# Graph attention with layer norm on eight cores: q's first products by halves, six homes for the transposed probabilities, and new orders on the helper engines

**Profile.** How to read it: one execution, slowest core, us unless ns; L and a number is a source line. 1 busy time by engine, 2 the same in 40 slices (tenths; PEclk the granted TensorE clock), 3 DMA queues, 4 the chain that set the end, 5 groups by cost and what they waited for, 6 DMA issues and landing times.

```text
span 116.9 us, 3382 instructions; the slowest of 8 cores (114.0 to 116.9 us)
## 1 busy us (share of the span) xinstructions
PE 108.6 (93%) x1444; PEld 86.7 (74%) x1444; DVE 77.1 (66%) x113; ACT 64.7 (55%) x107; POOL 49.7 (42%) x59
## 2 busy tenths in 40 slices
PE   7399999999999999999999999999999999899910
PEld 5155788888878888888888788878888787688900
DVE  0171785690887989994843998879977994406551
ACT  4222613736900059368166069946698669946961
POOL 1000000000000298699997099648993960152330
PEclk9999999999999999999999999999999999999998
DMA  2799999782000047994021023200124113420425
GB/s 73 166 261 276 328 265 352 179 246 104 0 1 6 6 86 107 294 391 116 0 67 28 0 53 77 63 0 6 34 62 117 65 34 86 149 102 2 179 90 179
DMA packets 9183, 13.60 MB, mean 116 GB/s; under 512 B 1360, under 2 KB 3920, under 8 KB 9168
## 3 DMA queue, kind: packets, MB, share of 16 engines
q1 hardware_dynamic: 8736, 12.99, 38.7%
q10 hardware_dynamic: 432, 0.39, 1.0%
HBM read 9.18 MB, written 2.10 MB: 96 GB/s over the span
## 4 chain that ended last, share of the span: by engine, by line
PE 79%; DMA 5%; ACT 5%; SPq 4%; issue 2%; POOL 1%; DVE 1%; POOLq 0%; ACTq 0%
PE ps_r L798 13%; PE ps_r L799 12%; PE ps_r L800 12%; PE ps_s L878 5%; PE ps_r L914 4%; SPq L271 4%; PE ps_r L915 4%; PE ps_r L918 4%; PE ps_r L897 4%; DMA x_raw<-in_xT 4%; PE ps_r L813 3%; PE ps_r L818 3%; PE ps_s L813 3%; PE ps_r L823 3%; PE ps_s L823 2%; PE ps_s L818 2%
## 5 line engine op out<-in xcount | busy, mean ns | idle before, releaser
L342 POOL TENSOR_TENSOR x_raw<-x_raw,row_max 128x1024 f32<-128x1024 f32 x8 | 15.6, 1962 | 43.6 <-DVE row_max L639 43.6
L464 ACT COPY w_stage<-w_stage 32x512 f32<-32x512 f32 x32 | 19.7, 617 | 3.8 <-PE ps_r L897 2.0
L349 POOL TENSOR_TENSOR x_raw<-x_raw,row_inv 128x1024 f32<-128x1024 f32 x8 | 15.2, 1912 | 1.6 <-DVE row_inv L645 1.6
L454 ACT ACTIVATE x_raw<-x_raw 128x1024 f32<-128x1024 f32 x8 | 8.5, 1059 | 10.6 <-POOL x_raw L342 10.5
L914 PE MATMUL ps_r<-wo_hi,oT_hi 128*128 128x512 f32 (+1 forms) x36 | 13.2, 373 | 0.0
L915 PE MATMUL ps_r<-wo_lo,oT_hi 128*128 128x512 f32 (+1 forms) x36 | 12.9, 366 | 0.0
L798 PE MATMUL ps_r<-wv_hi,x_hi 128*128 128x512 f32 x32 | 12.9, 403 | 0.0
L799 PE MATMUL ps_r<-wv_lo,x_hi 128*128 128x512 f32 x32 | 12.5, 390 | 0.0
L800 PE MATMUL ps_r<-wv_hi,x_lo 128*128 128x512 f32 x32 | 12.4, 389 | 0.0
L633 DVE TENSOR_TENSOR x_raw<-ps_s,no_edge 128x1024 f32<-128x1024 f32 x8 | 9.4, 1212 | 2.8 <-PE ps_s L878 2.8
L643 DVE TENSOR_REDUCE row_sum<-x_raw 128x16 f32<-128x1024 f32 x8 | 9.6, 1203 | 1.7 <-ACT x_raw L454 1.7
(11 more groups left out here) (84 smaller groups left out, 222.8 us busy)
## 6 DMA issues: line engine op xcount, KB each, us to landing
resid<-in_x SPq DMA_DIRECT2D x4, 512.0 KB, 8.9
w_stage<-w_stage SPq DMA_DIRECT2D x32, 64.0 KB, 2.1
x_raw<-in_xT SPq DMA_DIRECT2D x7, 256.0 KB, 8.2
out<-resid SPq DMA_DIRECT2D x7, 256.0 KB, 2.2
w_stage<-in_Wk SPq DMA_DIRECT2D x4, 256.0 KB, 8.1
w_stage<-in_Wv SPq DMA_DIRECT2D x4, 256.0 KB, 7.0
x_raw<-in_Wo SPq DMA_DIRECT2D x4, 256.0 KB, 6.3
w_stage<-in_Wq SPq DMA_DIRECT2D x3, 256.0 KB, 8.3
```

The source lines that it names most:

```text
L342: nc.gpsimd.tensor_tensor(scores[p % SB], scores[p % SB], row_max[:, p % SB, :].unsqueeze(2).to_broadcast([P, HEADS, NODES]), ALU.subtract ...
L349: nc.gpsimd.tensor_tensor(scores[p % SB], scores[p % SB], row_inv[:, p % SB, :].unsqueeze(2).to_broadcast([P, HEADS, NODES]), ALU.mult).th ...
L464: nc.scalar.copy(probsT[p % 2][quadrant(b, h), h], blocksT[p % 2][quadrant(b, h), h]).then_inc(diag_copied, 1)
```

**Old kernel.**

| | before |
|---|---|
| time, median of 3 runs | 118.8 us (118.42 to 119.34) |
| the profiled execution: its time, and the span of its slowest core | 118.77 us, 116.9 us (core 5) |
| spans of cores 0 to 7 | 116.8, 116.6, 116.5, 114.6, 116.5, 116.9, 116.4, 114.0 us |
| busy: TensorE, VectorE, ScalarE, GpSimd | 93%, 66%, 55%, 42% of the span |
| chain of waits: TensorE, DMA, ScalarE, the DMA queue's own | 79%, 5%, 5%, 4% |

**Reference program.**

```python
q = heads(x @ Wq + bq); k = heads(x @ Wk + bk); v = heads(x @ Wv + bv)   # 16 heads of 32
scores = jnp.einsum('bhqd,bhkd->bhqk', q, k) * scale
scores = jnp.where(mask[:, None] == 0, -jnp.inf, scores)
attn = jax.nn.softmax(scores, axis=-1)
out = jnp.einsum('bhqk,bhkd->bhqd', attn, v)
out = out.transpose(0, 2, 1, 3).reshape(b, s, D_MODEL) @ Wo + bo
x = _layernorm(x + out, axis=-1)
```

**Modification.**

1. q's first chunk is done by `first_q_chunk`: each half of the tokens (256 columns) by each half of the weight, hi by hi and then hi by lo, two thin dummies instead of three among them; then the four products of w_lo over all 512 tokens. VectorE makes the pieces in the same order (`first_pieces`). The warm-up has 10 dummies, not 9.
2. The transposed probabilities have six homes: four more in qT's and kT's first group, which are free once the scores of the first group are done.
3. ScalarE, VectorE, GpSimd and the queue of stores take their steps in another order; nothing is computed otherwise.

```diff
--- before.py
+++ after.py
@@ -32,7 +32,7 @@
     OB = 2
     BANKS = 4
     LAST = PAIRS - 1
-    WARM_UP = 9
+    WARM_UP = 10
     WARM_UP_COLS = 104
     RAMP_COLS = 160
     HALF = D // 2
@@ -96,7 +96,13 @@
 
 
         blocksT = [stage_half(0, k) for k in range(2)]
-        probsT = [stage_half(1, k) for k in range(2)]
+
+
+        def first_group_halves(of):
+            flat = of[:, 0].rearrange("p c n -> p (c n)").rearrange("p (t s j q) -> p t s j q", t=2, s=2, j=HEADS)
+            return [flat[:, k] for k in range(2)]
+
+        probsT = [stage_half(1, k) for k in range(2)] + first_group_halves(qT) + first_group_halves(kT)
 
 
         def score_buffers(g):
@@ -190,6 +196,10 @@
 
             return g * CH + c + HG
 
+        def x_lo_count(g, c):
+
+            return g * CH + c + HG
+
         def tokens(p):
             return slice(p % GP * P, (p % GP + 1) * P)
 
@@ -212,6 +222,16 @@
         def probsT_landed(p):
 
             return 16 * 4 * (p // 2 + 1)
+
+        def probsT_of(p):
+            return probsT[p % len(probsT)]
+
+        def probsT_free(engine, p):
+
+            if p >= len(probsT):
+                engine.wait_ge(attended, p - len(probsT) + 1)
+            elif p >= 2:
+                engine.wait_ge(scores_done, GP)
 
         def quadrant(b, h):
             return slice(b * NODES + h * DH, b * NODES + (h + 1) * DH)
@@ -264,11 +284,11 @@
             def transpose_across(p):
 
                 sp.wait_ge(blocksT_ready, p + 1)
-                wait(sp, attended, p - 1)
+                probsT_free(sp, p)
                 for b in range(2):
                     for kh in range(2):
                         qh = 1 - kh
-                        sp.dma_start(probsT[p % 2][quadrant(b, kh), qh], blocksT[p % 2][quadrant(b, qh), kh]
+                        sp.dma_start(probsT_of(p)[quadrant(b, kh), qh], blocksT[p % 2][quadrant(b, qh), kh]
                                      ).then_inc(probsT_in[p % 2], 16)
 
             def store(p):
@@ -300,7 +320,7 @@
             for c in range(CH):
                 sp.wait_ge(w_lo_ready["q"], c + 1)
                 load_weight("v", Wv, c)
-            sp.wait_ge(x_lo_ready, CH)
+            sp.wait_ge(x_lo_ready, x_lo_count(0, CH - 1))
             for c in range(CH):
                 load_weight("o", Wo, c)
             sp.wait_ge(biasesT_ready, 1)
@@ -321,8 +341,8 @@
             transpose_across(2)
             transpose_across(3)
             transpose_across(4)
+            store(0)
             transpose_across(5)
-            store(0)
             transpose_across(6)
             transpose_across(7)
             store(1)
@@ -383,35 +403,35 @@
             divide(0)
             shift(2)
             add_output_bias(0)
+            shift(3)
             divide(1)
-            shift(3)
             add_output_bias(1)
             divide(2)
             add_output_bias(2)
             add_output_bias(3)
-            add_output_bias(4)
             divide(3)
             shift(4)
+            add_output_bias(4)
+            add_output_bias(5)
             shift(5)
-            add_output_bias(5)
+            divide(4)
             add_output_bias(6)
-            add_output_bias(7)
             negate_mean(0)
+            divide(5)
+            negate_mean(1)
+            shift(6)
             inverse_deviation(0)
-            negate_mean(1)
-            divide(4)
-            divide(5)
-            shift(6)
             inverse_deviation(1)
             shift(7)
-            negate_mean(2)
             divide(6)
             divide(7)
+            negate_mean(2)
             negate_mean(3)
             inverse_deviation(2)
             inverse_deviation(3)
             negate_mean(4)
             inverse_deviation(4)
+            add_output_bias(7)
             negate_mean(5)
             inverse_deviation(5)
             negate_mean(6)
@@ -458,10 +478,10 @@
                 if p == 0:
                     act.wait_ge(w_lo_ready["k"], CH)
                 act.wait_ge(blocksT_ready, p + 1)
-                wait(act, attended, p - 1)
+                probsT_free(act, p)
                 for b in range(2):
                     for h in range(2):
-                        nc.scalar.copy(probsT[p % 2][quadrant(b, h), h], blocksT[p % 2][quadrant(b, h), h]
+                        nc.scalar.copy(probsT_of(p)[quadrant(b, h), h], blocksT[p % 2][quadrant(b, h), h]
                                        ).then_inc(diag_copied, 1)
 
             def attention_hi(p):
@@ -505,70 +525,70 @@
                 act.dma_start(staged["q"][:, 0, cols], Wq[0:P, cols]).then_inc(w_part_in("q", 0, i), 16)
             split_hi_first_chunk()
             weight_hi("k", 0)
-            weight_hi("k", 1)
             split_hi(0, 1)
             split_hi(0, 2)
+            weight_hi("k", 1)
+            split_hi(0, 3)
             weight_hi("k", 2)
-            split_hi(0, 3)
             split_hi(1, 0)
             weight_hi("k", 3)
+            split_hi(1, 1)
+            split_hi(1, 2)
             weight_hi("v", 0)
-            split_hi(1, 1)
+            q_to_sbuf(0)
+            split_hi(1, 3)
             weight_hi("v", 1)
-            split_hi(1, 2)
             weight_hi("v", 2)
-            split_hi(1, 3)
+            q_to_sbuf(1)
             weight_hi("o", 0)
-            weight_hi("v", 3)
-            q_to_sbuf(0)
-            q_to_sbuf(1)
-            weight_hi("o", 1)
             q_to_sbuf(2)
             q_to_sbuf(3)
+            k_to_sbuf(4)
+            weight_hi("o", 1)
             weight_hi("o", 2)
             weight_hi("o", 3)
+            weight_hi("v", 3)
             exponential(0)
-            k_to_sbuf(4)
+            k_to_sbuf(5)
             q_to_sbuf(4)
             exponential(1)
-            k_to_sbuf(5)
             q_to_sbuf(5)
+            exponential(2)
             q_to_sbuf(6)
-            exponential(2)
             k_to_sbuf(6)
+            exponential(3)
             copy_diagonal(0)
-            exponential(3)
             k_to_sbuf(7)
             q_to_sbuf(7)
             copy_diagonal(1)
             attention_hi(0)
             attention_hi(1)
+            exponential(4)
             copy_diagonal(2)
-            exponential(4)
+            exponential(5)
             copy_diagonal(3)
-            exponential(5)
             sum_squares(0)
             attention_hi(2)
             attention_hi(3)
             sum_squares(1)
             copy_diagonal(4)
+            exponential(6)
             normalise(0)
-            exponential(6)
             normalise(1)
             exponential(7)
-            sum_squares(2)
             copy_diagonal(5)
             copy_diagonal(6)
+            copy_diagonal(7)
             attention_hi(4)
             attention_hi(5)
-            copy_diagonal(7)
+            sum_squares(2)
             sum_squares(3)
             normalise(2)
+            normalise(3)
             attention_hi(6)
+            attention_hi(7)
             sum_squares(4)
-            attention_hi(7)
             sum_squares(5)
-            normalise(3)
             normalise(4)
             bring_in_square_root()
             sum_squares(6)
@@ -595,6 +615,17 @@
                 nc.vector.tensor_tensor(x_lo[:, g, c, :], x_raw[:, g, c, :], x_hi[:, g, c, :].bitcast(F32),
                                         ALU.subtract).then_inc(x_lo_ready, 1)
 
+            def first_pieces():
+
+                for i, cols in enumerate(in_parts("q", 0)):
+                    ts = slice(i * HOST_GN, (i + 1) * HOST_GN)
+                    dve.wait_ge(w_part_in("q", 0, i), 16)
+                    nc.vector.tensor_copy(w_hi["q"][:, 0, cols], staged["q"][:, 0, cols]).then_inc(w_hi_ready["q"], 1)
+                    dve.wait_ge(x_hi_ready, i + 1)
+                    nc.vector.tensor_tensor(x_lo[:, 0, 0, ts], x_raw[:, 0, 0, ts], x_hi[:, 0, 0, ts].bitcast(F32),
+                                            ALU.subtract).then_inc(x_lo_ready, 1)
+                weight_lo("q", 0)
+
             def mark_missing_edges():
                 dve.wait_ge(adj_in, 16)
                 nc.vector.tensor_scalar(no_edge[:], adj_sb, 0, NEG, ALU.is_equal,
@@ -624,7 +655,7 @@
             def mask_scores(p):
                 if p == 0:
                     dve.wait_ge(no_edge_ready, 1)
-                    dve.wait_ge(x_lo_ready, GROUPS * CH)
+                    dve.wait_ge(x_lo_ready, x_lo_count(GROUPS - 1, CH - 1))
                 if p == 2:
                     dve.wait_ge(w_lo_ready["o"], CH)
                 dve.wait_ge(scores_done, group_end(p))
@@ -695,83 +726,81 @@
                 nc.vector.tensor_scalar(resid[:, LAST, cols], resid[:, LAST, cols], mean_var[:, 0:1],
                                         rstd[:, LAST:], ALU.subtract, ALU.mult).then_inc(last_normed, 1)
 
-            weight_hi("q", 0)
-            weight_lo("q", 0)
-            split_lo(0, 0)
+            first_pieces()
             weight_lo("k", 0)
+            split_lo(0, 1)
```

(109 more changed lines are left out.)

**Effect.** Change in run time: -1.1%.

| | before | after |
|---|---|---|
| time, median | 118.84 us | 117.91 us |
| ratio after to before | | 0.9886 (0.9843 to 0.9928) |
| the profiled execution: its time, its slowest core's span | 118.77 us, 116.9 us | 117.88 us, 116.0 us |
| TensorE's last product ends (slowest core) | 111.48 us | 108.18 us |
| ScalarE starts the last deviation | 113.45 us | 112.56 us |

The change is faster by 1.1% by the ratio; the two medians stand 0.93 us, or 0.8%, apart. The last product ends 3.30 us sooner, but the span is only 0.9 us shorter. In some executions one die ran at a lower clock, and their times are left out of every comparison here, so that the bias alone put back and the new head alone have one time each, without an interval, and are read from core 5, on the die that kept its clock.

What follows compares the result with a forecast made beforehand. The prediction took TensorE to bound the kernel where the change acts first. From 118.8 us it took 2.0 us for the head and 0.4 us for the six homes, giving 116.4 us, range 114.8 to 118.3 us.

Steps and rivals of the forecast that it cites:

- The head: Start of the kernel, q's first products: 1.4 us less 0.3 plus 0.3 plus 0.6, a gain of 2.0 us.
- The early rise of TensorE's rate: At the head: TensorE leaves half rate before about 10.3 us; worth up to 2.9 us, put at 0.6 us.
- The start by halves and the dummy fewer: q's first product at about 4.4 us: 1.4 us gained, 0.3 us lost waiting for weight, 0.3 us for the dummy.
- the work behind the head lets the gain through: From 5.8 us on TensorE has hardly a gap, so what the head saves moves everything behind it.
- The transfer ahead of the attention of pairs 6 and 7: At attend(6), a 2.01 us wait for a transposed block's transfer falls away with six homes: 0.4 us gained.
- the other orders "give nothing by themselves": The other new orders keep GpSimd and ScalarE from holding back the gain, and add no gain themselves.
- The strongest way to the other side: Gap and fewer dummies hold one core's rise back, VectorE's order makes TensorE wait: 120.3 us; slower by over 1%: 0.08.

Runs made afterwards that it cites:

- the bias alone put back: The changed kernel with only GpSimd's bias of the last pair moved to its idle time behind negate_mean(3): 117.12 us, one time, ratio 0.977.
- the new head alone: The kernel before with q's first chunk by halves, two thin dummies and ten warm-up dummies; two homes and old orders kept: 116.67 us, one time, ratio 0.974.
- two steps of that tail put back: The changed kernel with GpSimd's last-pair bias behind negate_mean(3) and ScalarE's sum_squares(4) ahead of attention_hi(7): 115.56 us, ratio 0.9621.
- the squares alone put back: The changed kernel with only ScalarE's sum_squares(4) put back ahead of attention_hi(7): 115.90 us, ratio 0.9679.

**Why the prediction was right in its range, and the step of it that failed.**

The forecast was 116.4 us, in a range from 114.8 to 118.3; measured were 117.91 us, 1.1% faster (ratio 0.9886, 0.9843 to 0.9928). The direction and the range held, and the size was off: 2.4 us were forecast, and the median moved by 0.9. That the range held is in part luck: the head gave 0.8 us more than its term, which hid a third of a loss of 2.4 us that the forecast did not have.

The main cause of the outcome is a gain on TensorE, most of it lost again behind it. Up to TensorE's last product the change gained 3.30 us (it ended at 108.18 us and not at 111.48, on the slowest core of either profile). Then the new order of the tail lost 2.41 us: from VectorE's last add to ScalarE's last deviation it took 4.34 us and not 1.93. The remainder is the 0.9 us by which the span is shorter (116.0 and not 116.9 us). With two steps of that tail put back and nothing else changed, it took 1.23 us, and the kernel 115.56 us, ratio 0.9621 (0.9578 to 0.9664).

- **The head, forecast at 2.0 us: the mechanism was right, the term was too small.** The head is what TensorE does before k's first product, which started 2.78 us sooner. The early rise of TensorE's rate was put at 0.6 us, for fear that not every core would get it. It was worth about 1.9 us: with a warm-up of 14 dummy matmuls instead of 9, and nothing else changed, the kernel before took 117.36 us (ratio 0.9794, 0.9759 to 0.9829), and k's first product started 2.07 us sooner, of which q's earlier start is only 0.18. The start by halves and the dummy fewer, put at 1.4 less 0.3 plus 0.3 us, brought about 0.7 together, by difference. The Trainium skill, "TensorE: Matmul & The Clock Gate", section "Part 1: The HAM clock gate (the "warmup" mystery)", says that the throttled state is the default and that activity releases it. By that rule the trace agrees: on core 5, with the idle time after the warm-up of 1.80 us, four products took 2.08 us, and without it 1.20 us. But the forecast gave core 7's early rise to its shorter idle time, and that reading does not hold. Core 2 of the same execution had the same warm-up, waited the same 0.91 us and started at the same 4.95 us, and its four products took 2.08 us where core 7's took 1.20. What set them apart stays open; with the gap filled by 14 dummies all eight cores had the full rate by the end of these four products.
- **That the work behind the head lets the gain through: right in the main.** The kernel before with the new head alone took 116.67 us, one time, ratio 0.974, with its old tail at 1.94 us. But a core that starts very early waits later: there core 5 had k's first product 3.80 us sooner and its last add 2.38 us sooner, and TensorE waited 1.1 us of it for the hi part of x's second chunk.
- **The transfer ahead of the attention of pairs 6 and 7, forecast at 0.4 us: right as far as the trace shows.** TensorE's gain grew from 2.78 us at k's first product to 3.30 us at its end, 0.52 us more, and after the change it no longer waits there. The forecast said that TensorE stood still about 0.7 us there; the trace has a wait of 0.36 us there, and the attention of the two pairs took 0.57 us longer with it than after the change (2.01 us and not 1.44). Other cores differ: core 3, whose k starts at 9.35 and 9.42 us, has its last add 0.93 us sooner, which homes and orders brought together, and no run gave the kernel before six homes alone. But the six homes (buffers) of the transposed probabilities are worth much more inside the new order than this sum says. With the two steps of the tail put back and only two homes, the kernel took 119.25 us, ratio 0.998 (0.9936 to 1.0025), against 115.56 us with six: ScalarE, which in the new order copies the diagonals of pairs 5 to 7 in one go, waited for a free home, and TensorE stood still for 2.36 us. The homes pay for an order that needs them.
- **That the other orders "give nothing by themselves": this step failed.** The orders of ScalarE and GpSimd were passed over as neutral, and two of their steps took more away than the head's miss gave: the tail grew by 2.41 us. ScalarE's squares of pair 4 had been put behind attention_hi(7), its step that takes pair 7's attention from TensorE; that step waits for an output block that TensorE finishes at 102.6 us, and minus their mean was ready at 99.22 us. GpSimd, which waits for these squares, had been given the last pair's bias (1.30 us) behind them and ahead of minus the mean of pair 5. So the squares of pair 5 began at 106.75 us, and behind them in ScalarE's list stood a normalise, a table load of 1.28 us, more squares, two normalises and the last deviation. With the squares alone put back the kernel took 115.90 us (ratio 0.9679, 0.9602 to 0.9757), with the bias alone 117.12 us, one time (ratio 0.977). The remaining moves did help: with these two put back the tail took 1.23 us, 0.70 us less than before the change. The Trainium skill, "TensorE: Matmul & The Clock Gate", section "Architectural detail: the array is 16× 32×32, not 1× 128×128", says that ScalarE takes its instructions strictly in order. The trace agrees: for 2.41 us ScalarE stood at attention_hi(7) with ready squares behind it.
- **The strongest way to the other side, a rise held back on one core and VectorE's new order making TensorE wait: not on the slowest core of this profile, but elsewhere.** There TensorE waited for no engine from 6.4 us to its end, and the loss came from ScalarE and GpSimd, which the forecast did not name on that side. With the squares alone put back, two cores kept the lower rate until about 9.4 us, and their spans were 114.7 us against 112.7 to 113.2 us of the others. With both steps put back, TensorE of the slowest core waited 0.67 us for a weight's lo part and 0.83 us for a part of k, both from VectorE, and its span was 113.7 us against 112.6 to 113.2 us. No core had both; the 3.9 us that lie between the forecast and its 120.3 us for this way came in no run.

The rows of the kernel before could have told it. There the squares of pair 4 stood ahead of attention_hi(7), and the last deviation started 0.8 us after the variance was ready (at 112.65 us); there was no slack left on this list for a step to be moved behind such a wait.

**What to carry to other kernels.**

An engine whose work ends the kernel needs its list checked step by step once TensorE gets faster: a step that is ready must not stand behind one that waits for TensorE, and a filler (here a bias that ran at 90.06 us when put back, 17.5 us before the add that needs it) belongs where its engine stands still, not between two links of a chain. Price two such moves together, as one can hide the other: 2.98 and 1.26 us alone, 3.11 us together. And before an early start is bought by cutting products into pieces, try to fill the gap with dummies; here that alone gave 2.1%, more than the whole change as it stood.

**What the runs showed of the hardware.**

**The rate after idle time.** A fall can come later than the idle time. On core 1 of the kernel before, TensorE was idle from about 4.0 to 5.7 us; the stretches behind it:

```profile
core 1: us, PE busy (x), PEclk, DMA share, GB/s
4.00:5.70 1.70, 0.06 (x2) 1.00 0.69 185
5.70:7.40 1.70, 1.58 (x7) 1.00 0.86 186
7.40:10.30 2.90, 2.90 (x7) 0.54 0.94 272
```

The first four products ran at the full rate (1.19 us), and then the clock fell to half, though the engine was busy. With both steps of the tail put back but only two homes, the same came after 2.36 us of idle time: full rate from 97.75 us, the lower one from about 99.0 us. With six homes neither the idle time nor the fall was there. The granted clock in the records is not always to be trusted: on core 5 of the kernel before it reads 1.00 from 7.9 to 10.3 us, while seven matmuls were done there, as on core 1, where it reads 0.5. The products' own durations decide. The Trainium skill, "TensorE: Matmul & The Clock Gate", section "Seeing it yourself", warns that the trace events of the clock gate have been observed to be unreliable. By that warning the trace agrees, with 1.00 on core 5 where the products took twice their time.

**The same past can end at two rates.** In the kernel before, cores 2 and 7 ran the same warm-up (TensorE busy for 3.28 us of the first 4.1 us on both) and then waited 0.91 us. Their next products:

```profile
4.95 2.08 PE L813 MATMUL ps_r<-x_hi,wq_hi 128*128 128x512 f32 x4 [0.91 <-ACT x_hi L426]
```

```profile
4.95 1.20 PE L813 MATMUL ps_r<-x_hi,wq_hi 128*128 128x512 f32 x4 [0.91 <-ACT x_hi L426]
```

Core 2 is at the lower rate and core 7 at the full one. Cores 3 and 4 are such a pair too, at 4.85 us after 0.81 us of idle time: 1.19 and 2.07 us. So a short gap leaves it open which core gets the rise, and the metric is that of the slowest core. With the gap filled by 14 dummies the four products took 1.18 to 1.21 us on seven cores and 1.56 us on the eighth.

**A short gap before the rise went with a late rise.** With the squares alone put back, cores 6 and 4 waited 0.40 and 0.59 us for the second half of q's weight; a pair of half-width products took 0.63 us before the gap and still after it, until about 9.4 us, and the spans were 114.7 us against 113.0 us of core 0. In the whole change cores 0 and 6 waited longer at the same place, 0.74 and 0.79 us, but after pairs of 0.40 us, and the pairs behind took 0.40 us too. On cores 1, 2 and 7 of the first kernel, also at 0.63 us but without a wait, the pairs took 0.40 to 0.41 us from 6.7 us on at the latest. No run changed this gap alone, so that it is the cause is not shown.

**A table load in a running list costs its own length.** In the kernel after, it ran from 108.30 to 109.58 us (1.28 us), between a normalise that ended at 108.28 and an activation that began at 109.59. The Trainium skill, "ScalarE: Activation LUTs", section "What ACT_TABLE_LOAD costs", gives about 1283 ns for the load, which the trace confirms, and a drain of about 1380 ns besides; no such time shows here.
